# A graph network with experts: stores of blocks' rows and of the counts' digits issued by ScalarE instead of SyncE

## The chip, the cores and the metric

The kernel runs on one core of one Trainium2 chip. Its time is the device time of one execution in microseconds (us); the number compared is the median of the runs. Before the change that is 2838.51 us, from three runs between 2835.91 and 2842.87 us. The engines are called PE (TensorE), DVE (VectorE), ACT (ScalarE), POOL (GpSimd) and SP (SyncE, which only issues transfers and waits).

## The reference, cut to what matters

6250 nodes with 256 features pass through three layers of a graph network, each followed by a normalisation over all nodes, and then through a layer of 8 experts with top-1 routing. Cut to the part that the change touches:

```python
def gin(h, Wa, ba, Wb, bb):                       # one layer; 106250 edges (src, dst), sorted by dst
    agg = h + jax.ops.segment_sum(h[src], dst, num_segments=n)
    hid = jax.nn.relu(agg @ Wa + ba)
    return hid @ Wb + bb

h = bn(jax.nn.relu(gin(x, W1a, b1a, W1b, b1b)), g1, be1)
h = bn(jax.nn.relu(gin(h, W2a, b2a, W2b, b2b)), g2, be2)
h = bn(jax.nn.relu(gin(h, W3a, b3a, W3b, b3b)), g3, be3)
x = x + h
x = x + ffn(layernorm(x))                         # 8 experts, 256 -> 1024 -> 256
```

## The kernel before

Everything is written by hand: each engine has its own program, in order, and they meet at semaphores. The three layers are called run 0, run 2 and run 3 in the code (run 1 is a slow path that these inputs don't take).

**Slots.** A layer is cut into slots, numbered `s` in the code, and each engine's program walks over the same slots (`fast_first` and `fast_later`). In a slot one group of 512 edges is handled: POOL gathers their source rows with four indirect transfers (L952, into a ring of three groups), DVE makes one-hot matrices (L1951), PE sums the rows with them (L1459, L1461), ACT copies the sums out of PSUM (L1149, `copy_sums`), PE turns them (L1472) and DVE adds them to `agg` (L1967). Run 0 gathers 142 groups, runs 2 and 3 gather 108 each.

**The dense part.** The first edges are not gathered but multiplied: a matrix of counts (which node receives how often from which) times the rows of the layer before. It is consumed in tiles (`dense_tile`, L1561), in run 0 two tiles per slot from slot 34 to slot 133. Two tiles make a unit in run 0 (five in runs 2 and 3). For a unit SP loads its counts as bytes (`load_unit`, L733, `a_first<-a_dram`) and its rows (L737, `h_first<-h_dram`); ACT casts the counts (`cast_tile`, L1202) and PE multiplies. SP's ring of three units lets it issue a unit's loads two slots ahead of their use, as soon as ACT has cast (L732) and PE has used (L736) the unit that lay in the buffer before.

**The counts are built in run 0.** In windows of five slots PE counts edges (L1499, L1500), ACT takes the sums (L1163 to L1165), PE turns them, DVE cuts ten digits out (L2027) and ACT writes them as bytes into `stage8` (`keep_digit`, L1178). Every second window (24 in all) `stage8` is full and stored: 12 stores of 1600 KB (L765, `a_dram<-stage`), in the slot after the window's last digit. `stage8` is a single buffer, so the first digit of the next window waits for the landing (`after(act, a8_out, ...)`, L1177).

**Blocks.** When all sums of a block of 256 nodes are there, the block passes through the two matrices, at slot `b` of a table (`PLAN`): PE's first product at `b`, the second at `b`+1, turning at `b`+2 (L1386, L1400, L1412), with ACT's steps behind each. At `b`+2 ACT writes half of the block's rows (`mlp_rows_hi`, L1121, `row_out`) and DVE the other half (`mlp_rows`, L1898, which raises `u_read`). In slot `b`+3 the rows are stored to DRAM for the next layer (`store_rows`, L707, 512 KB). 23 blocks in run 0 and 23 in run 2 are planned so; two more per layer follow at the layer's end. In run 0, SP also fills a part of `dispatch_dram` with zeros behind each of the first eight stores (`zero_fill`, L746, 1032 KB).

All stores and loads named here are issued by SP, in this order within a slot of run 0: the block's store, the zero fill, the digits' store, the unit's loads. Each waits, in SP's program, for its own semaphore:

```python
sp.wait_ge(u_read, nth(run, n) + 1)                    # store_rows, L706
sp.wait_ge(digit_kept, (int(w) + 1) * DIGITS)          # digits, L764
sp.wait_ge(a_ready, tile_no(run, old))                 # load_unit, L732
sp.wait_ge(dense_done, tile_no(run, old))              # load_unit, L736
```

Of the kernel before, what the change touches and what calls it, by code (L numbers as in the profile page):

```python
# [18 lines left out]
P = 128  # L19
# [219 lines left out]
def gnn_moe_program(nc, t, out):  # L239

    with ExitStack() as ctx:
# [374 lines left out]
        def nth(run, n):  # L616
            return run * NBLOCKS + n
# [44 lines left out]
        slow_turned_at = bank[2][:, 0:D]  # L662
        slow_degs_at = bank[2][0:1, D:D + P]

        block = ctx.enter_context(nc.Block())


        @block.sync
        def _(sp):
# [29 lines left out]
            for rows_of in h_dram:  # L699
                for half in range(HALVES):  # L700
                    sp.dma_start(rows_of[NPAD:SRC_ROWS, half * D:(half + 1) * D], blank[0:SRC_ROWS - NPAD, 0:D]).then_inc(zero_rows, 16)

            def store_rows(run, n):
                idx, size, is_short = block_of(run, n)
                first = (idx - LAG) * NODES_B
                sp.wait_ge(u_read, nth(run, n) + 1)  # L706
                sp.dma_start(h_dram[LAYER_OF[run] + 1][first:first + size, :].rearrange("(c p) d -> p c d", p=P),  # L707
                             places(is_short)[2][:, :, :].bitcast(F32)).then_inc(short_out if is_short else rows_out, 16)

            def load_degs(run, n):  # L710
                idx, size, _ = block_of(run, n)
# [43 lines left out]
            with sp.Else():  # L755
                for s in range(SLOTS_END[0]):
                    if s - 3 in PLAN[0]:
                        n = ORDER[0].index(PLAN[0][s - 3])
                        store_rows(0, n)
                        if n < EXPERTS:  # L760
                            zero_fill(n)
                    w = (s - BUILD_AT - 12) / WIN_SLOTS
                    if w in range(1, WINDOWS, 2):
                        sp.wait_ge(digit_kept, (int(w) + 1) * DIGITS)  # L764
                        sp.dma_start(a8_dram[int(w) // 2].rearrange("j c n -> c j n"),  # L765
                                     stage8[:, :, :, :].rearrange("c j i n -> c j (i n)")).then_inc(a8_out, 16)
                    if s == DENSE_AT - 2:
                        sp.wait_ge(zero_rows, 16 * LAYERS * HALVES)
                        load_unit(0, 0)
                        load_unit(0, 1)  # L770
                    for u in range(2, units_of(0)):
                        if tile_slot(0, (u - 2) * UNIT[0]) == s:
                            load_unit(0, u)
                sp.wait_ge(deg_done, 2)
                sp.dma_start(deg_dram[:, 0:DEG_FROM].rearrange("o (w n) -> (o w) n", n=P), deg_low).then_inc(deg_out, 16)
                sp.dma_start(deg_dram[:, DEG_FROM:], deg_row[:, :]).then_inc(deg_out, 16)
                for n in (FULL - 1, FULL):
                    store_rows(0, n)
            sp.end_ifs()
            sp.wait_ge(deg_out, 32)  # L780

# [3 lines left out]
            with sp.If(later > 0):  # L785
                sp.wait_ge(turn[1], (GROUPS * CHUNKS + TILES) * SLOW_STEPS + 1)
                sp.dma_start(deg_dram, deg_full[:, :]).then_inc(deg_out, 16)
                for n in range(FULL + 1):
                    store_rows(1, n)
                sp.wait_ge(deg_out, 48)  # L790
            with sp.Else():
                skip(sp, 1, (rows_out, 16 * FULL), (short_out, 16))
# [5 lines left out]
            for run in range(2, RUNS):  # L798
                last = run == RUNS - 1
                with sp.If(later > 0):  # L800
                    for n in range(FULL - 1):
                        if not last:
                            store_rows(run, n)
                        next_degs(run, n)
                    if last:
                        sp.wait_ge(x_cleared, 1)
                        load_x([x_back] * len(X_PARTS))
                with sp.Else():
# [6 lines left out]
                    for s in range(SLOTS_END[run]):  # L815
                        for u in range(2, units_of(run)):
                            if tile_slot(run, (u - 1) * UNIT[run]) == s:
                                load_unit(run, u)
                        if s - 3 in PLAN[run]:
                            n = ORDER[run].index(PLAN[run][s - 3])  # L820
                            if not last:
                                store_rows(run, n)
                            next_degs(run, n)
                    if last:
                        sp.wait_ge(x_cleared, 1)
# [1 line left out]
                sp.end_ifs()  # L827
                for n in (FULL - 1, FULL):
                    if not last:
                        store_rows(run, n)  # L830
                        next_degs(run, n)


# [194 lines left out]
        def _(act):  # L1028
# [144 lines left out]
            def keep_digit(w, i):  # L1173
                d = w * DIGITS + i
                act.wait_ge(digit_ready, d + 1)
                if w % 2 == 0 and i == 0:
# [2 lines left out]
                                     digit[:, d % 2, :].rearrange("p (j n) -> p j n", n=P), ACT.Copy,  # L1179
                                     accum_out=found[:, d:d + 1]).then_inc(digit_kept, 1)  # L1180

            def build_turned(s):
                w, a = divmod(s - BUILD_AT - 7, WIN_SLOTS)
                if 0 <= w < WINDOWS and a < len(TURNS):
# [20 lines left out]
            def fast_first():  # L1205
                for s in range(SLOTS_END[0]):
                    build_turned(s)
                    if 0 < s <= slots_of(0):
                        copy_sums(0, s - 1)
                    mlp_steps(0, s)  # L1210
                    for t in tiles_in(0, s + 1):
                        cast_tile(0, t)
                    build_steps(s)

            def fast_later(run):
                for t in tiles_in(run, 0):
                    cast_tile(run, t)
                for s in range(SLOTS_END[run]):
# [4 lines left out]
                    if 0 < s <= slots_of(run):  # L1223
                        copy_sums(run, s - 1)
                    mlp_steps(run, s)

            def finish_layer(run):
                for step in (mlp_hid, mlp_u, mlp_rows_hi):
# [1165 lines left out]
```

## Time and profile before

| what | before |
|---|---|
| median of three runs | 2838.51 us |
| the profiled execution's own time | 2845.76 us |
| its span | 2844.0 us |
| granted TensorE clock, mean | 0.895 |
| run 0 / run 2 / run 3, dense part, about | 286 to 952 / 1019 to 1570 / 1661 to 2220 us |

The engines' busy times over the span, and the span in 40 slices of 71 us (digits are tenths; 9 is 90% or more):

```profile
PE 2344.5 (82%) x12546; PEld 1902.7 (67%) x12546; DVE 1315.2 (46%) x3010; ACT 1183.0 (42%) x2316; POOL 1718.3 (60%) x1680
PE   2566877889898678999999678999998773799998
ACT  3233544455456233444443133444443241364553
PEclk8578999899999889999999678999999765899999
DMA  6768999899899879999998369989897564233322
```

The dense part of run 0 is slices 5 to 13, run 2 is slices 15 to 22, run 3 slices 24 to 31. PEclk is the granted clock; DMA is the mean busy share of the 16 DMA engines. "Idle before" in the rows below is an engine's idle time directly ahead of an instruction, and the name behind the arrow is what ended it. SPq is SP's own queue: an issue of a transfer, or a wait in front of one.

### The profile page before, as it was taken

Reading aid. Unit: us, or ns where it says so; the run is one execution under the profiler, and the core shown is the slowest. Engines: PE = TensorE matmul, PEld = TensorE weight load, DVE = VectorE, ACT = ScalarE, POOL = GpSimd, SP = SyncE. Lnnn points to the kernel's source line nnn. Section 1 sums busy time; section 2 is a strip of 40 time slices with the busy share of each in tenths; the row PEclk is TensorE's granted clock in tenths of the full one; section 3 lists DMA queues with packets and bytes.
Section 4 is the critical chain, followed back from the end, with each engine's and each line's share of the span. In section 5 each row is a group of like instructions: output and inputs, shape, how many; then the busy total and the mean of one; then the engine's idle time right before and its main releaser. Section 6 shows DMA issues by size and latency. Waiting matters only on the chain.

```text
span 2844.0 us, 40687 instructions
## 1 busy us (share of the span) xinstructions
PE 2344.5 (82%) x12546; PEld 1902.7 (67%) x12546; DVE 1315.2 (46%) x3010; ACT 1183.0 (42%) x2316; POOL 1718.3 (60%) x1680
## 2 busy tenths in 40 slices
PE   2566877889898678999999678999998773799998
PEld 1344655656676557788787457788787572688887
DVE  5666665667676322222333222222223264476676
ACT  3233544455456233444443133444443241364553
POOL 3777666567677647777677347777777206234344
PEclk8578999899999889999999678999999765899999
DMA  6768999899899879999998369989897564233322
GB/s 210 234 193 241 316 304 298 281 302 317 302 311 334 260 252 329 315 340 334 316 326 277 124 246 328 316 308 313 306 319 237 168 233 138 85 112 104 106 93 45
DMA packets 297896, 708.99 MB, mean 249 GB/s; under 512 B 36035, under 2 KB 151820, under 8 KB 290009
## 3 DMA queue, kind: packets, MB, share of 16 engines
q0 software_dynamic: 123056, 394.64, 42.6%
q1 hardware_dynamic: 172458, 310.22, 31.5%
q8 instruction: 99, 1.62, 0.2%
q10 hardware_dynamic: 2176, 1.63, 0.2%
q14 instruction: 107, 0.88, 0.1%
HBM read 608.89 MB, written 95.15 MB: 248 GB/s over the span
## 4 chain that ended last, share of the span: by engine, by line
PE 46%; issue 5%; DVE 5%; POOL 4%; DMA 2%; ACT 1%; SPq 1%; DVEq 0%; POOLq 0%; ACTq 0%
PE bank L1561 20%; PE bank L1721 5%; PE bank L1459 4%; PE bank L1461 3%; PE bank L1386 3%; PE bank L1400 3%; POOL rows L952 2%; PE bank L1389 2%; PE bank L1699 2%; PE bank L1472 2%; POOL dispatch_dram L989 1%; PE bank L1619 1%; PE bank L1638 1%; DVE hmid_parts L2323 1%; DMA h_late<-h_dram 1%
## 5 line engine op out<-in xcount | busy, mean ns | idle before, releaser
L952 POOL DMA_INDIRECT rows<-h_dram,idx_cols x1432 | 1474.5, 1030 | 662.2 <-issue 414.1
L1561 PE MATMUL bank<-a_late,h_late 128*128 128x512 f32 x2400 | 604.5, 402 | 36.0 <-DMA h_late<-h_dram 30.7
L1561 PEld LDWEIGHTS bank<-a_late,h_late 128*128 128x128 f32 x2400 | 447.4, 191 | 138.0 <-issue 50.1
L1459 PE MATMUL bank<-rows,onehot 128*128 128x256 f32 (+1 forms) x1432 | 412.4, 317 | 144.3 <-issue 97.1
L1967 DVE TENSOR_TENSOR agg<-agg,bank 128x256 f32 x358 | 149.0, 416 | 725.1 <-PE bank L1472 720.6
L1459 PEld LDWEIGHTS bank<-rows,onehot 128*128 128x128 f32 x1432 | 289.4, 202 | 165.8 <-issue 159.7
L1149 ACT COPY partial<-bank 128x256 f32<-128x256 f32 (+1 forms) x358 | 133.5, 373 | 600.5 <-PE bank L1461 600.5
L1461 PE MATMUL bank<-rows,onehot 128*128 128x256 f32 x1432 | 381.8, 296 | 0.0
L1951 DVE TENSOR_TENSOR onehot<-iota,rel_cols 128x512 fp32r<-128x512 f32 x358 | 246.0, 688 | 201.4 <-PE bank L1461 194.8
L1202 ACT CAST a_late<-a_late 128x1024 fp32r<-128x1024 uint8 x300 | 303.4, 1049 | 14.8 <-issue 10.2
L1461 PEld LDWEIGHTS bank<-rows,onehot 128*128 128x128 f32 x1432 | 292.1, 204 | 0.2
L1561 PE MATMUL bank<-a_first,h_first 128*128 128x512 f32 x800 | 227.6, 430 | 57.8 <-DMA h_first<-h_dram 57.5
L1178 ACT ACTIVATE stage<-digit 128x640 uint8<-128x640 int32 x240 | 176.2, 735 | 230.6 <-DVE digit L2027 222.0
L1016 POOL DMA_INDIRECT out_dram<-region,numbers x64 | 84.2, 1316 | 235.8 <-DVE region L2311 202.4
L1561 PEld LDWEIGHTS bank<-a_first,h_first 128*128 128x128 f32 x800 | 156.7, 203 | 93.6 <-issue 42.0
L1721 PE MATMUL bank<-w_parts,hmid_parts 128*128 128x256 f32 (+1 forms) x1536 | 199.7, 289 | 0.0
L2019 DVE TENSOR_SCALAR src_hot<-iota,win_cols 128x640 bf16<-128x640 f16 x480 | 199.2, 437 | 0.0
L1499 PE MATMUL bank<-src_hot,dst_hot 128*128 128x320 bf16 x480 | 152.8, 330 | 51.8 <-ACT agg L1165 31.3
L1721 PEld LDWEIGHTS bank<-w_parts,hmid_parts 128*128 128x128 f32 (+1 forms) x1536 | 190.4, 191 | 1.1 <-issue 0.2
L1386 PE MATMUL bank<-agg,w_gnn 128*128 128x256 f32 x600 | 169.9, 418 | 7.1 <-DVE row_out L1898 7.0
L1699 PE MATMUL bank<-bufT_parts,w_parts 128*128 128x512 f32 (+1 forms) x768 | 174.3, 388 | 0.3 <-DVE bufT_parts L2287 0.3
L1699 PEld LDWEIGHTS bank<-bufT_parts,w_parts 128*128 128x128 f32 x768 | 145.4, 190 | 27.1 <-issue 0.7
(262 smaller groups left out, 3078.2 us busy)
## 6 DMA issues: line engine op xcount, KB each, us to landing
h_late<-h_dram SPq DMA_DIRECT2D x60, 1280.0 KB, 8.0
h_first<-h_dram SPq DMA_DIRECT2D x100, 512.0 KB, 8.4
a_late<-a_dram SPq DMA_DIRECT2D x60, 640.0 KB, 7.9
h_dram<-row_out SPq DMA_DIRECT2D x48, 512.0 KB, 4.8
rows<-h_dram,idx_cols POOLq DMA_INDIRECT x1432
a_dram<-stage SPq DMA_DIRECT2D x12, 1600.0 KB, 8.0
agg<-in_L_ffn_w_dram SPq DMA_DIRECT2D x16, 1024.0 KB, 5.4
a_first<-a_dram SPq DMA_DIRECT2D x100, 128.0 KB, 8.4
```

The lines of the kernel that those rows point to most:

```text
L952: pool.indirect_dma_start(row_slot(o)[:, c, 0:2 * D].bitcast(F32), None, h_dram[LAYER_OF[run]], bass.IndirectOffsetOnAxis(ap=idx_cols[:, c ...
L1178: nc.scalar.activation(stage8[:, :, i, w % 2 * P:(w % 2 + 1) * P], digit[:, d % 2, :].rearrange("p (j n) -> p j n", n=P), ACT.Copy, accum_ ...
L1202: nc.scalar.copy(a_of(run)[:, t % A_RING[run], :].rearrange("c (s n) -> c s n", n=NODES_B), a8_of(run)[:, q, :, t % UNIT[run], :]).then_in ...
L1386: ins = pe.matmul(to, wgt(run, 0, k, m), agg[:, k, idx * NODES_B:idx * NODES_B + size], start=(k == 0), stop=(run <= 1 and k == HALVES - 1))
L1459: pe.matmul(to[:, 0:width], onehot[:, o % 2, c, :], row_slot(o)[:, c, D:D + width], start=(c == 0), stop=False)
L1461: ins = pe.matmul(to[:, 0:D], onehot[:, o % 2, c, :], row_slot(o)[:, c, 0:D], start=False, stop=(c == CHUNKS - 1))
L1499: pe.matmul(bank[2][:, 0:QH], marks, hots[:, 0:QH], start=first, stop=last)
L1561: ins = pe.matmul(bank[per_half * m + w][:, :], h_of(run)[:, q, i, part * D + m * P:part * D + (m + 1) * P], a_of(run)[:, t % A_RING[run], ...
L1699: ins = pe.matmul(bank[q % 4][:, 0:cols], w_parts[:, 0, a, k * FF + f * P:k * FF + (f + 1) * P], bufT_parts[:, b, k, n * HALF_T * P:n * HA ...
L1721: ins = pe.matmul(bank[4 + c % 2][0:m, 0:D], hmid_parts[n][:, a, f, at:at + m], w_parts[:, 1, b, f * D:(f + 1) * D], start=(f == 0 and a + ...
L1951: dve.tensor_tensor(onehot[:, o % 2], iota[:, :].unsqueeze(1).to_broadcast([P, CHUNKS, P]), rel_cols[:, col:col + CHUNKS].unsqueeze(2).to_ ...
L2019: dve.tensor_scalar(src_hot[:, n % S_RING, 0:QS], iota16[:, :], win_cols[:, w % 2, 1, k:k + 1], win_cols[:, w % 2, 2, k:k + 1], ALU.is_equ ...
```

## The change

The rows' stores of planned blocks and the digits' stores move from SP's program to ACT's. In ACT's slot `s` of run 0 the digits' store stands behind the copy of the sums, and the block's store at the end of the slot, behind the digits. In run 2 the block's store is at the end of the slot. The conditions are the same (`u_read`, `digit_kept`), as are the slots. The stores of the two last blocks of a layer stay with SP, and so do the zero fills, which no longer have a store's wait ahead of them.

```diff
+        def store_rows(eng, run, n):
+
+            idx, size, is_short = block_of(run, n)
+            first = (idx - LAG) * NODES_B
+            eng.wait_ge(u_read, nth(run, n) + 1)
+            eng.dma_start(h_dram[LAYER_OF[run] + 1][first:first + size, :].rearrange("(c p) d -> p c d", p=P),
+                         places(is_short)[2][:, :, :].bitcast(F32)).then_inc(short_out if is_short else rows_out, 16)
...
                 for s in range(SLOTS_END[0]):
                     if s - 3 in PLAN[0]:
                         n = ORDER[0].index(PLAN[0][s - 3])
-                        store_rows(0, n)
                         if n < EXPERTS:
                             zero_fill(n)
-                    w = (s - BUILD_AT - 12) / WIN_SLOTS
-                    if w in range(1, WINDOWS, 2):
-                        sp.wait_ge(digit_kept, (int(w) + 1) * DIGITS)
-                        sp.dma_start(a8_dram[int(w) // 2].rearrange("j c n -> c j n"),
-                                     stage8[:, :, :, :].rearrange("c j i n -> c j (i n)")).then_inc(a8_out, 16)
...
                         if s - 3 in PLAN[run]:
                             n = ORDER[run].index(PLAN[run][s - 3])
-                            if not last:
-                                store_rows(run, n)
                             next_degs(run, n)
...
+            def store_digits(s):
+
+                w = (s - BUILD_AT - 12) / WIN_SLOTS
+                if w in range(1, WINDOWS, 2):
+                    act.wait_ge(digit_kept, (int(w) + 1) * DIGITS)
+                    act.dma_start(a8_dram[int(w) // 2].rearrange("j c n -> c j n"),
+                                  stage8[:, :, :, :].rearrange("c j i n -> c j (i n)")).then_inc(a8_out, 16)
...
                     if 0 < s <= slots_of(0):
                         copy_sums(0, s - 1)
+                    store_digits(s)
                     mlp_steps(0, s)
                     for t in tiles_in(0, s + 1):
                         cast_tile(0, t)
                     build_steps(s)
+                    if s - 3 in PLAN[0]:
+                        store_rows(act, 0, ORDER[0].index(PLAN[0][s - 3]))
...
                     mlp_steps(run, s)
+                    if s - 3 in PLAN[run] and run < RUNS - 1:
+                        store_rows(act, run, ORDER[run].index(PLAN[run][s - 3]))
```

What this does to the programs shows best in slots 51 and 52 of run 0. SP's program before, from the rows' load of slot 50 on (L733 and L737 are a unit's loads, L765 the digits, L707 a block's rows, L746 a zero fill):

```order
L737 DMA h_first<-h_dram 128x1024
L765 DMA a_dram<-stage_60 128x5x2560
L733 DMA a_first<-a_dram 128x2x512
L737 DMA h_first<-h_dram 128x1024
L707 DMA h_dram<-row_out 128x2x512
L746 DMA dispatch_dram<-blank 1024x1x258
L733 DMA a_first<-a_dram 128x2x512
L737 DMA h_first<-h_dram 128x1024
```

The same place in SP's program with the change (the loads are now L734 and L738, the zero fill L747):

```order
L738 DMA h_first<-h_dram 128x1024
L734 DMA a_first<-a_dram 128x2x512
L738 DMA h_first<-h_dram 128x1024
L747 DMA dispatch_dram<-blank 1024x1x258
L734 DMA a_first<-a_dram 128x2x512
L738 DMA h_first<-h_dram 128x1024
```

The digits' store and the block's store are gone; nothing but the zero fill stands between the loads of one slot and the next.

ACT's program before, from the last digits of slot 50 on; slot 51 begins with the cast that takes turned counts (L1171), slot 52 with the next L1171:

```order
L1178 ACTIVATE stage_60,route<-digit 128x5x128 x2
L1171 CAST agg<-bank 128x256
L1149 COPY partial<-bank 128x257
L1121 CAST row_out<-bank 128x2x256
L1202 CAST a_first<-a_first 128x512 x2
L1171 CAST agg<-bank 128x384
L1149 COPY partial<-bank 128x257
L1202 CAST a_first<-a_first 128x512 x2
L1178 ACTIVATE stage_60,route<-digit 128x5x128 x3
L1149 COPY partial<-bank 128x257
```

And with the change (every line number is 7 lower, L1202 has become L1203; L1180 is the digits' store, L670 the block's):

```order
L1171 ACTIVATE stage_60,route<-digit 128x5x128 x2
L1164 CAST agg<-bank 128x256
L1142 COPY partial<-bank 128x257
L1180 DMA a_dram<-stage_60 128x5x2560
L1114 CAST row_out<-bank 128x2x256
L1203 CAST a_first<-a_first 128x512 x2
L1164 CAST agg<-bank 128x384
L1142 COPY partial<-bank 128x257
L1203 CAST a_first<-a_first 128x512 x2
L1171 ACTIVATE stage_60,route<-digit 128x5x128 x3
L670 DMA h_dram<-row_out 128x2x512
L1142 COPY partial<-bank 128x257
```

The digits' store stands ahead of `row_out`'s cast in slot 51; the block's store stands behind the three digits of slot 52, the first of which (L1171, `stage_60`) waits for the landing of that same digits' store.

## Rows read from the trace of the kernel before

**Rows 1.** The profile's page, POOL's gathers (count | busy us, mean ns | idle, what ended it).

```profile
L952 POOL DMA_INDIRECT rows<-h_dram,idx_cols x1432 | 1474.5, 1030 | 662.2 <-issue 414.1
```

**Rows 2.** Waits of engines, 286 to 940 us (waited for: us in total, times, longest us).

```profile
POOL rows L952 <- PE bank L1461: 106.4, 51, 8.9
ACT a_first L1202 <- DMA a_first<-a_dram: 95.6, 25, 10.2
PE bank L1561 <- DMA h_first<-h_dram: 57.2, 16, 7.4
PEld bank L1561 <- ACT a_first L1202: 21.0, 6, 5.9
ACT stage L1178 <- DMA a_dram<-stage: 4.7, 1, 4.7
```

**Rows 3.** Waits of SP's queue, 286 to 940 us.

```profile
SPq L707 <- DVE row_out L1898: 143.7, 18, 16.0
SPq L765 <- ACT stage L1178: 103.6, 10, 17.2
```

**Rows 4.** Timeline of SP, 396 to 440 us (start us, us, what).

```profile
408.46 0.36 SPq L765 DMA_DIRECT2D a_dram<-stage  x1
408.92 0.47 SPq L733 DMA_DIRECT2D a_first<-a_dram  x1
...
412.18 0.51 SPq L707 DMA_DIRECT2D h_dram<-row_out  x1
412.73 1.48 SPq L746 DMA_DIRECT2D dispatch_dram<-blank  x1
414.31 6.88 SPq L733 DMA_DIRECT2D a_first<-a_dram  x1
```

**Rows 5.** Timeline of ACT, 396 to 420 us (in brackets: idle before).

```profile
397.55 1.15 ACT L1202 CAST a_first<-a_first 128x512 fp32r<-128x512 uint8 x2
...
411.64 0.38 ACT L1149 COPY partial<-bank 128x257 f32<-128x257 f32 x1
419.36 1.14 ACT L1202 CAST a_first<-a_first 128x512 fp32r<-128x512 uint8 x2 [7.34 <-DMA a_first<-a_dram]
```

**Rows 6.** Stretches: us, busy PE, PEld, DVE, ACT, POOL, clock, DMA share, GB/s.

```profile
310.70:890.60 579.90, 486.23 (x2710) 367.97 (x2709) 378.82 (x972) 302.08 (x764) 386.31 (x341) 0.94 0.91 302
890.60:916.50 25.90, 23.31 (x138) 17.95 (x137) 17.76 (x43) 17.11 (x44) 19.41 (x18) 1.00 1.03 378
```

**Rows 7.** The same view, seven stretches of five slots without a late load.

```profile
384.30:411.60 27.30, 26.77 (x162) 20.88 (x161) 20.45 (x55) 17.80 (x46) 21.81 (x19) 1.00 0.78 250
453.30:486.30 33.00, 29.70 (x169) 23.88 (x169) 23.21 (x60) 18.79 (x49) 23.39 (x21) 0.95 0.91 279
...
sum 210.10, PE 193.20 PEld 150.39 DVE 153.75 ACT 126.45 POOL 156.33; mean PE 27.60 PEld 21.48 DVE 21.96 ACT 18.06 POOL 22.33
```

**Rows 8.** SP's issue of rows L707: duration ns min/median/max; its landing.

```profile
L707 SPq DMA_DIRECT2D h_dram<-row_out x48: 359/364/512, 250.0 to 1656.3; - x48
...
DMA to landing us min/median/max: 2.8/4.8/13.9
```

**Rows 9.** Landing of the digits' stores, L765.

```profile
DMA to landing us min/median/max: 7.5/8.0/14.5
```

**Rows 10.** Landing of the zero fills, L746.

```profile
DMA to landing us min/median/max: 10.6/12.0/19.2
```

**Rows 11.** Timeline of ACT and DVE in run 2, 1156 to 1167 us.

```profile
1161.70 0.37 ACT L1149 COPY partial<-bank 128x256 f32<-128x256 f32 x1 [2.32 <-PE bank L1461]
1162.28 0.68 DVE L1898 TENSOR_TENSOR row_out<-bank,row_out 128x512 fp32r<-128x512 f32 x1
1166.05 0.38 ACT L1149 COPY partial<-bank 128x256 f32<-128x256 f32 x1 [3.03 <-PE bank L1461]
```

**Rows 12.** Timeline of ACT: last digit of a window, first of the next, 449 to 461 us.

```profile
450.65 0.38 ACT L1149 COPY partial<-bank 128x257 f32<-128x257 f32 x1
...
460.06 0.74 ACT L1178 ACTIVATE stage<-digit 128x640 uint8<-128x640 int32 x1 [3.58 <-DVE digit L2027]
```

More of the change, by code:

```diff
@@ L701, in _ @@
                     sp.dma_start(rows_of[NPAD:SRC_ROWS, half * D:(half + 1) * D], blank[0:SRC_ROWS - NPAD, 0:D]).then_inc(zero_rows, 16)
[L703 to L708, printed above, removed]
             def load_degs(run, n):
@@ L777, in _ @@
                 for n in (FULL - 1, FULL):
-                    store_rows(0, n)
+                    store_rows(sp, 0, n)
             sp.end_ifs()
@@ L788, in _ @@
                 for n in range(FULL + 1):
-                    store_rows(1, n)
+                    store_rows(sp, 1, n)
                 sp.wait_ge(deg_out, 48)
@@ L802, in _ @@
                         if not last:
-                            store_rows(run, n)
+                            store_rows(sp, run, n)
                         next_degs(run, n)
@@ L820, in _ @@
                             n = ORDER[run].index(PLAN[run][s - 3])
-                            if not last:
-                                store_rows(run, n)
                             next_degs(run, n)
@@ L829, in _ @@
                     if not last:
-                        store_rows(run, n)
+                        store_rows(sp, run, n)
                         next_degs(run, n)
```

## The prediction, made before the changed kernel was run

> **What bounds the kernel now.** The time is a sum over stages, so I read the slices first (table above) to see which stages have stores at all: run 0 and run 2. Run 3 stores nothing and can't change. Then I read the waits of each engine within run 0's dense part, because only there does a load come late. PE stands idle 57.2 us in 16 pieces for the rows of a unit, ACT 95.6 us in 25 pieces for its counts, and PE another 21.0 us for ACT's cast of such late counts [rows 2]. PE alone loses 57.2 + 21.0 = 78 us there.
>
> Why are the loads late? SP's own waits answer it: in the same stretch SP stands 143.7 us in front of blocks' stores (until DVE has written the rows) and 103.6 us in front of digits' stores (until ACT has kept the last digit) [rows 3]. A wait of SP costs nothing while no load is due. So I took one place and compared two clocks. The counts' buffer of the next unit is free when ACT has cast the unit before in it, at 397.55 + 1.15 = 398.7 us [rows 5]. The load is issued at 408.92, right behind the digits' store at 408.46 [rows 4]: 10 us late, by a wait that has nothing to do with it. The unit behind it meets the block's store (412.18) and the zero fill (412.73), and its issue, which began at 414.31, takes 6.88 us [rows 4]. ACT, ready for its cast at 411.64 + 0.38 = 412.0, starts it at 419.36, idle 7.34 us of that [rows 5]. That is the pattern: nearly all of the 25 waits stand behind a digits' store or a store with a zero fill. Stores without a fill, from slot 76 on, delay loads too, but ACT doesn't notice.
>
> **What a freed SP is worth.** The idle sums are no price by themselves, since what is idle may be made up. I cut the dense part at the copies of every fifth slot, from 310.7 to 890.6 us: 17 stretches of five slots in 579.9 us [rows 6]. Seven of them have no late load; they take 210.1 us together, between 27.3 and 33.0, mean 30.0 [rows 7]. The other ten take (579.9 - 210.1) / 10 = 37.0. If they go at the pace of the seven, the gain is 10 x 7.0 = 70 us. With the slowest of the seven as the pace it is 40 us, with the fastest 97. The 78 us of PE's idle time say the same. The gain per stretch cannot pass POOL: its four gathers per slot take (1474.5 + 414.1) / 1432 = 1.32 us each with the time between them [rows 1], 26.4 us per five slots, so 27.3 is already near the floor and 30.0 is not. The seven stretches also show the clock that comes with steady work, 1.00 in the fastest against 0.94 over all [rows 6, 7]; that is in the 70 already.
>
> **What the change adds.** Four things.
>
> 1. ACT issues 23 + 12 = 35 transfers in run 0. An issue takes SP 0.36 us [rows 8]; for ACT I take the same, 12.6 us in all. ACT is busy 302 of 579.9 us [rows 6], but its copy of the sums often follows its last digit at once, and queued behind ACT's issue are that copy and with it PE's next sums. I count half, 6 us; bounds 0 and 12.6.
>
> 2. The digits' store is now issued behind the next copy instead of right after the last digit, some 0.5 to 1 us later, and the first digit of the next window waits for its landing. In a window without such a store the copy ends at 450.65 + 0.38 = 451.0 and the first digit is kept at 460.06 [rows 12]: 9 us of room. The landing takes 8.0 us at the median, 14.5 at worst [rows 9]. ACT was once held by it for 4.7 us [rows 2]. I take 0.5 us for each of 11 windows, 5 us. Bounds: nothing, and 11 x (14.5 - 9.0) = 61 us. The value is near the lower end because the median is.
>
> 3. The zero fills (seven within the dense part) stay in SP's queue ahead of loads and land after 12.0 us, at most 19.2 [rows 10]. Without the wait ahead of them they start earlier, and the load behind gains the same room. I take 1 us each, 7 us; bounds 0 and 29 (the first rival).
>
> 4. ACT waits for `u_read`. In run 0 the store stands at the end of ACT's slot `b`+3, behind two or three digits, and DVE wrote the rows a slot earlier: no wait. In run 2 ACT's copy ends at 1161.70 + 0.37 = 1162.1 and DVE's rows at 1162.28 + 0.68 = 1163.0, so ACT waits 0.9 us and issues for 0.36. Behind it stand a cast of 1.05 us for the next slot and the copy at 1166.05, ahead of which ACT is idle 3.03 us [rows 11]. 1.3 us fits into that 23 times. Cost 0; at most 23 x 1.3 = 30 us if that idle time were gone. SP's waits cost nothing in run 2, as no load there is awaited after the first, so there is no gain either.
>
> Nothing changes in the two last blocks of a layer, and the blocks' rows are needed only when the next layer starts, so the later store (some 7 us) is hidden by the blocks behind it, except perhaps 1 us at each layer's end.
>
> **Sum.** -70 + 6 + 5 + 7 + 0 = -52 us. Against the profiled execution: 2845.76 - 52 = 2793.8. That execution lies 7.3 us above the median of the runs shown, which is what will be compared: 2838.5 - 52 = 2786.5, so 2787 us.
>
> **Rivals.**
>
> *The transfers, not the waits, make the loads late.* For: the stretch moves 302 GB/s at a DMA share of 0.91 [rows 6]; in 510 us instead of 580 it would be 343 GB/s, and the fills still stand ahead of loads. Of the 17 stores that SP issues there with a large transfer, ten are digits and seven are fills. If what stands behind fills stays late, 7/17 of the 70, 29 us, are lost instead of 7: gain 52 - 22 = 30, time 2808. Against: 378 GB/s were reached for 25.9 us [rows 6].
>
> *Only issue time is saved.* If all lateness came from the queue's transfers, which merely interleave differently, SP would save its 35 issues of 0.36 us [rows 8] and no more: 12.6 us, time 2826, and half of that may go back on ACT, to 2832. The wait of 10 us between rows 4 and 5 speaks against it. The Trainium skill, "DMA: Bandwidth & Descriptors", section "Issuing engines are not separate DMA queues", says that starting transfers from several engines saves only the sequencer's time to initiate them, usually small beside the transfer. By that rule the time would be this rival's. [...]
>
> *Slower: the digits' landing becomes ACT's wait.* Now the loads are on time and run beside the digits' 1600 KB instead of behind them. If each landing took the 14.5 us of the slowest one, ACT would stand 5.5 us in 11 windows, and what lies behind it is the digits' chain with DVE and the copy of the sums: 61 us in place of 5. With all of point 1 (12.6) and of the fills (29) the sum is -70 + 61 + 13 + 29 = +33, time 2871. It decides for slower from a landing of about 12 us in every window if the fills cost their 29. For: one landing of 14.5 happened while a fill ran. Against: the median of 8.0 [rows 9].
>
> *Faster than forecast: POOL's floor.* If all 17 stretches went at 27.3 us, they would take 464, a gain of 116 - 18 = 98 us, time 2741. Against: five of the seven undisturbed ones don't.
>
> **Chances.** Forecast 0.66 (its own range 2767 to 2806: pace of the slowest free stretch with few costs, or all costs small), transfers 0.13, issue time alone 0.08, slower 0.07, floor 0.06. A change of 0.3%, 8.5 us, is about what the measurement can tell from none. Half of "issue time alone" falls within that. So faster 0.66 + 0.13 + 0.04 + 0.06 = 0.89, same 0.04, slower 0.07. The range for 8 in 10 is 2762 to 2830: it takes in the transfers' rival and most of issue time, and leaves out the floor and the slower case.
>
> **What would show it.** In the profile after: PE's wait for `h_first` and ACT's for `a_first` in run 0 fall from 57.2 and 95.6 us to under 15 and 25, and what is left stands behind zero fills. SP no longer waits in front of L707 within run 0's slots, only at L732 and L736. ACT's wait for `a_dram<-stage` rises from 4.7 us to 5 to 15. The run 0 part, 310.7 to 890.6 us, shrinks by 50 to 60 us. Run 2 and run 3 keep their length within 2 us. I am wrong in the main step if the waits of rows 2 vanish and run 0 doesn't shorten (another engine took over), and in the first if the loads are issued on time and still land late.

## The result: faster, but by a third of the forecast

| | before | changed |
|---|---|---|
| median of 12 runs each | 2835.87 us | 2817.89 us |
| ratio of the runs, 95% interval | | 0.9932 (0.9914 to 0.9951) |
| span of the profiled execution | 2844.0 us | 2816.5 us |

The change saves 0.68%, 18 us by the medians' difference; in a second comparison on another chip the ratio was 0.9918 (0.9886 to 0.9950). The forecast was 52 us, and 2817.89 lies inside the range of 2762 to 2830 but far from 2787. The sign was right, the size was not: the measured gain is about a third of the forecast one.

First the steps that came true. These are four of the longest waits of the changed kernel's engines from 286 to 940 us, the stretch of [rows 2] (lines have moved: L1567 is the dense product, L1203 the cast, L1171 the keeping of a digit, L1505 the counting of edges):

```profile
PEld bank L1505 <- DVE src_hot L2025: 109.3, 106, 8.8
ACT stage L1171 <- DMA a_dram<-stage: 71.0, 7, 14.1
PE bank L1505 <- DVE src_hot L2025: 52.3, 46, 8.5
DVE digit L2033 <- ACT stage L1171: 42.9, 8, 9.6
```

PE's wait for `h_first` has fallen from 57.2 us to 2.6 and its wait for ACT's cast, 21.0 us before, is gone [rows 2]. ACT's wait for late counts has fallen from 95.6 us to 2.0 (8.3 in a second trace of the changed kernel):

```profile
  DMA a_first<-a_dram: 2.0, 3
```

SP's own queue, same stretch, now waits only for what its loads need, not for a store's data [rows 3]:

```profile
SPq L738 <- PE bank L1567: 331.6, 96, 10.3
SPq L733 <- ACT a_first L1203: 199.4, 73, 11.5
```

And here is what took its place: ACT stands 71.0 us in seven pieces, the longest 14.1, in front of the first digit of a window until the digits' store before it has landed. It was one piece of 4.7 us. PE's counting in turn stands longer for DVE's one-hot matrices: 109.3 and 52.3 us above, where the kernel before had these two rows:

```profile
PEld bank L1499 <- DVE src_hot L2019: 72.2, 99, 3.5
PE bank L1499 <- DVE src_hot L2019: 16.6, 43, 1.9
```

The landing itself has become slower. The first row is the issue by ACT, 12 times; the second the time to landing, which was 7.5/8.0/14.5 [rows 9]:

```profile
L1180 ACTq DMA_DIRECT2D a_dram<-stage x12: 366/366/379, 216.2 to 916.7; - x12
DMA to landing us min/median/max: 7.6/13.1/18.6
```

The same place as in [rows 4, 5], after. First ACT: the digits' store at 391.84, and then the next digit:

```profile
391.84 0.37 ACTq L1180 DMA_DIRECT2D a_dram<-stage  x1
...
395.28 1.15 ACT L1203 CAST a_first<-a_first 128x512 fp32r<-128x512 uint8 x2
409.87 0.74 ACT L1171 ACTIVATE stage<-digit 128x640 uint8<-128x640 int32 x1 [13.44 <-DMA a_dram<-stage]
```

SP, which no longer waits for that store, puts a zero fill and three pairs of loads beside it (the third `h_first` load comes at 402.7):

```profile
386.68 0.79 SPq L747 DMA_DIRECT2D dispatch_dram<-blank  x1
388.38 0.37 SPq L734 DMA_DIRECT2D a_first<-a_dram  x1
391.70 0.32 SPq L738 DMA_DIRECT2D h_first<-h_dram  x1
393.99 0.37 SPq L734 DMA_DIRECT2D a_first<-a_dram  x1
396.48 0.32 SPq L738 DMA_DIRECT2D h_first<-h_dram  x1
396.89 0.43 SPq L734 DMA_DIRECT2D a_first<-a_dram  x1
```

DVE cannot cut a third digit until ACT has kept one (two buffers), and PE's counting waits for DVE's next one-hot, which stands behind that digit:

```profile
401.26 0.43 DVE L2025 TENSOR_SCALAR src_hot<-iota,win_cols 128x640 bf16<-128x640 f16 x1
410.73 0.49 DVE L2033 TENSOR_SCALAR digit<-agg 128x640 int32<-128x640 int32 x1 [9.04 <-ACT stage L1171]
```

```profile
403.21 0.30 PE L1506 MATMUL bank<-src_hot,dst_hot 128*128 128x322 bf16 x1
411.64 0.45 PE L1505 MATMUL bank<-src_hot,dst_hot 128*128 128x320 bf16 x1 [8.12 <-DVE src_hot L2025]
```

A landing at 409.8, ACT at 409.87, DVE at 410.73, PE at 411.64: a wait of ACT's reaches PE within 2 us, and PE loses 8.12 us. Before, ACT lost 7.34 us at this place for a late load [rows 5]. One wait was traded for another.

Whether the landing is slowed by company shows in the stretches while it lasts (us, busy PE, PEld, DVE, ACT, POOL, clock, DMA share, GB/s). After, for the store at 391.84 and for the first store of all, beside which no load runs:

```profile
391.84:409.80 17.96, 10.31 (x62) 7.15 (x60) 8.32 (x21) 3.87 (x9) 13.20 (x12) 0.95 1.05 373
216.20:223.80 7.60, 4.47 (x31) 3.33 (x29) 5.00 (x13) 1.34 (x4) 6.08 (x6) 0.96 0.98 336
```

The same queue needs 7.6 us where it is alone with the gathers and 18.0 where loads and a fill run beside it, at a DMA share of 1.05 and 373 GB/s. So it is not ACT's queue in itself that is slow: the store shares the DMA engines with what else is in flight. In the kernel before, loads were issued close to the store as well, 0.5 and 1.0 us behind it, but on the same queue and behind it, and in the 11 us ahead of it SP's wait had kept all loads away. That store, at 408.46, landed within 9.6 us:

```profile
408.46:418.06 9.60, 7.41 (x48) 5.26 (x46) 8.08 (x21) 2.79 (x7) 7.77 (x7) 1.00 0.97 320
```

With the change a fill stands 5.2 us ahead of the store and loads 3.5 and 0.1 us ahead, on another queue. The fill is still in flight when the store starts (no fill of this run landed within 10.6 us), and so is the last load. The Trainium skill, "DMA: Bandwidth & Descriptors", section "Issuing engines are not separate DMA queues", says that transfers started by different engines end up on the same 16 DMA engines and interleave. The trace agrees with that half of the rule (373 GB/s shared, 18.0 us instead of 7.6); the other half, that only issue time is saved, it does not bear out here, since 95.6 us of ACT's waits became 2.0.

Where the time went, by the stretches of [rows 6]. Between the copies of slots 36 and 121 the kernel before takes 579.9 us, the changed one 555.8 (555.9 in the table below, from unrounded times, and 556.1 in a second trace). The whole stretch after:

```profile
309.70:865.50 555.80, 477.92 (x2709) 367.98 (x2709) 377.31 (x972) 302.33 (x763) 385.82 (x342) 0.94 0.92 315
```

The seven stretches of five slots without a late load went from 30.0 to 30.5 us each, the other ten from 37.0 to 34.2. Those ten, of the changed kernel, in one sum:

```profile
sum 342.30, PE 281.36 PEld 214.75 DVE 223.65 ACT 175.72 POOL 228.40; mean PE 28.14 PEld 21.48 DVE 22.36 ACT 17.57 POOL 22.84
```

Run 2 from the copy of its first slots and run 3 moved by less than 4 us between copies 141 and 357 (609.5 to 605.6 and 631.9 to 633.7 us). A second trace of the changed kernel has 611.6 and 633.3 us, so this is within what two traces differ by: nothing was won or lost there, as forecast.

### The profile page after: what moved, and what is told of

Read it like the earlier page. It is cut to its first block, busy times and chain, and to the rows that moved or that the text cites. A ratio compares the mean times of both kernels' runs of the same rounds, so it can differ in the third digit from the quotient of the medians.

```text
span 2816.5 us, 40687 instructions
## 1 busy us (share of the span) xinstructions
PE 2334.0 (83%) x12546; PEld 1899.4 (67%) x12546; DVE 1313.4 (47%) x3010; ACT 1186.1 (42%) x2316; POOL 1722.0 (61%) x1680
## 3 DMA queue, kind: packets, MB, share of 16 engines
q1 hardware_dynamic: 152074, 266.44, 27.5%
## 4 chain that ended last, share of the span: by engine, by line
PE 47%; issue 5%; DVE 5%; POOL 4%; DMA 2%; ACT 1%; SPq 0%; DVEq 0%; POOLq 0%; ACTq 0%
PE bank L1567 20%; PE bank L1727 5%; PE bank L1465 4%; PE bank L1467 3%; PE bank L1392 3%; PE bank L1406 3%; PE bank L1395 2%; POOL rows L945 2%; PE bank L1705 2%; PE bank L1478 2%; POOL dispatch_dram L982 1%; PE bank L1625 1%; PE bank L1644 1%; DVE hmid_parts L2329 1%; DMA h_late<-h_dram 1%
## 5 line engine op out<-in xcount | busy, mean ns | idle before, releaser
L1567 PE MATMUL bank<-a_late,h_late 128*128 128x512 f32 x2400 | 606.6, 403 | 36.8 <-DMA h_late<-h_dram 31.5
L1567 PEld LDWEIGHTS bank<-a_late,h_late 128*128 128x128 f32 x2400 | 448.4, 192 | 139.3 <-issue 50.8
L1203 ACT CAST a_late<-a_late 128x1024 fp32r<-128x1024 uint8 x300 | 303.2, 1049 | 35.7 <-DVE row_out L1904 12.5
L1171 ACT ACTIVATE stage<-digit 128x640 uint8<-128x640 int32 x240 | 176.6, 736 | 299.4 <-DVE digit L2033 223.1
L1505 PE MATMUL bank<-src_hot,dst_hot 128*128 128x320 bf16 x480 | 149.7, 324 | 80.7 <-DVE src_hot L2025 54.5
L1567 PE MATMUL bank<-a_first,h_first 128*128 128x512 f32 x800 | 211.6, 406 | 2.6 <-DMA h_first<-h_dram 2.6
L1567 PEld LDWEIGHTS bank<-a_first,h_first 128*128 128x128 f32 x800 | 146.8, 190 | 31.3 <-issue 3.2
## 6 DMA issues: line engine op xcount, KB each, us to landing
a_dram<-stage ACTq DMA_DIRECT2D x12, 1600.0 KB, 13.1
```

The costliest lines, as they stand in the source:

```text
L1171: nc.scalar.activation(stage8[:, :, i, w % 2 * P:(w % 2 + 1) * P], digit[:, d % 2, :].rearrange("p (j n) -> p j n", n=P), ACT.Copy, accum_ ...
L1203: nc.scalar.copy(a_of(run)[:, t % A_RING[run], :].rearrange("c (s n) -> c s n", n=NODES_B), a8_of(run)[:, q, :, t % UNIT[run], :]).then_in ...
L1505: pe.matmul(bank[2][:, 0:QH], marks, hots[:, 0:QH], start=first, stop=last)
L1567: ins = pe.matmul(bank[per_half * m + w][:, :], h_of(run)[:, q, i, part * D + m * P:part * D + (m + 1) * P], a_of(run)[:, t % A_RING[run], ...
```

## The experiments

Theory after the result: the late loads are gone and were worth what was forecast, but the digits' landing, slowed by those same loads, gives back more than half. Rivals: ACT's issues and waits for stores eat the gain wherever they are; or run 0 has a pace of its own, set by the DMA engines, that no order of stores can beat. Of each variant the table gives the ratio to the kernel before on the same chip, and from its trace the stretch between the copies of slots 36 and 121, with its ten and seven parts. Two traces of one kernel differ by a few us there (502.5 and 507.0 us for one of them), so steps of under 5 us in these columns are not read.

| kernel | ratio (95%) | slots 36 to 121 | each of ten | each of seven | ACT waits for digits' landing, 286 to 940 us | ACT waits for late counts |
|---|---|---|---|---|---|---|
| before | 1 | 579.9 | 37.0 | 30.0 | 4.7 | 95.6 |
| the change | 0.9932 (0.9914 to 0.9951) | 555.9 | 34.2 | 30.5 | 71.0 | 2.0 |
| rows only on ACT | 0.9906 (0.9872 to 0.9941) | 552.4 | 33.9 | 30.6 | none listed | 80.1 |
| digits only on ACT | 0.9933 (0.9902 to 0.9964) | 569.3 | 35.4 | 30.7 | 17.7 | 54.0 |
| change, loads held behind digits | 0.9862 (0.9824 to 0.9899) | 537.3 | 32.4 | 30.5 | 27.3 | 12.6 |
| change, digits in two parts, one count | 0.9777 (0.9742 to 0.9812) | 523.7 | 30.6 | 31.2 | 18.9 (rows' and other steps) | 5.5 |
| before, digits in two parts | 0.9921 (0.9893 to 0.9949) | 558.8 | 34.3 | 30.9 | none listed | 77.1 |
| change, two parts, two counts | 0.9772 (0.9743 to 0.9801) | 515.0 | 30.5 | 30.0 | none listed | 12.5 |
| the same, fills ahead of run 0 | 0.9750 (0.9715 to 0.9785) | 502.5 | 29.1 | 30.1 | none listed | none listed |

### Rows only

```diff
+                    w = (s - BUILD_AT - 12) / WIN_SLOTS        # back in SP's slot, ahead of the loads
+                    if w in range(1, WINDOWS, 2):
+                        sp.wait_ge(digit_kept, (int(w) + 1) * DIGITS)
+                        sp.dma_start(...).then_inc(a8_out, 16)
...
-                    store_digits(s)
```

> Only the blocks' rows are stored by ScalarE; the digits' stores are back in SyncE's program at their old place. Theory (the digits on a queue of their own share the DMA engines with loads that are now on time, so their landing slows from 8.0 to 13.1 us and holds ScalarE at its single buffer): with digits ahead of the loads in SyncE's queue again, the median landing is 7.5 to 10 us and ScalarE's wait for it under 15 us (71 with both moved); SyncE waits some 100 us in front of digits' stores again, and the casts wait 30 to 55 us for late counts, all behind digits. About 2810 us (2803 to 2820), that is no worse than with both moved. Rival (ScalarE's time for issues and waits in front of them is what eats the gain, wherever the transfer is): most of that time is the rows' 23 issues, so this stays at 2818 or above and the landing doesn't matter.

Measured: ratio 0.9906, landing 7.5/8.1/9.9 us. The waits:

```profile
ACT a_first L1208 <- DMA a_first<-a_dram: 80.1, 19, 10.4
PE bank L1571 <- DMA h_first<-h_dram: 46.9, 18, 7.9
```

The landing is fast again, as the theory says, and the time is no worse than with both moved. It is fast although loads are issued right behind it on SP's queue: of the store at 537.66 the next loads stand 0.5 and 1.0 us behind, and it landed in 8.0 us. Whether their place behind it in one queue protects it, or only that no load was issued in the 11 us ahead of it, no run separates. The gain being intact speaks against the first rival, since 46 of the 58 issues are still on ACT. But late counts cost 80.1 us of ACT's waits, more than the 30 to 55 expected. Taking away the rows' wait removed 15.5 of 95.6 us, though the stretch fell by 27.5; so idle sums were a poor guide to how the lateness divides between digits and rows.

### Digits only

The digits on ACT, the rows of blocks on SP as before (the diff of the change without its `store_rows` lines).

> Only the digits' stores are issued by ScalarE; the blocks' rows are back in SyncE's program. Theory: the loads behind blocks' stores with a zero fill come late again (casts wait 30 to 50 us), and the digits' landing is slow where loads are on time, 10 to 13 us at the median, ScalarE waiting 30 to 60 us for it. Both costs together: 2825 to 2842 us, about the kernel before. Rival (issue time on ScalarE): 12 issues are few, the time is below 2818.

Measured: ratio 0.9933, landing median 8.9 us, ACT's wait for it 17.7 us, late counts 54.0 us. The time is the changed kernel's, better than expected (landing 10 to 13 us, ACT's wait 30 to 60). The rival asked for a time below 2818 us; 0.9933 of the two medians before (2835.87 and 2838.51) is 2817 and 2820 us, so this run does not decide against it. I had counted both costs in full; but where the rows' wait still holds loads back, the landing stays quick, so the second cost was a quarter of what the change shows. The two costs exclude each other in part, which is the theory's own mechanism, and I had not carried it through.

### The loads held behind the digits

```diff
+                    w = (s - BUILD_AT - 13) / WIN_SLOTS        # the slot after a digits' store
+                    if w in range(1, WINDOWS, 2):
+                        sp.wait_ge(a8_out, 16 * (int(w) // 2 + 1))
```

> The change, and SyncE holds its loads of the slot after a digits' store until these have landed. Theory (loads beside the digits slow their landing): one pair of loads fewer or two beside them, landing back to 8 to 11 us at the median, ScalarE's wait for it 10 to 30 us instead of 71; the held loads come up to 8 us later, of 14 to 17 us of room, so casts wait under 20 us. 2795 to 2810 us. Rival (the landing is slow for another reason, the gathers or the queue itself): landing stays at 13 us and more, SyncE's hold makes loads late on top, 2825 us or more.

Measured: ratio 0.9862, landing 7.6/8.9/16.4 us, ACT's wait for it 27.3 us. SP's queue and the landing:

```profile
SPq L734 <- DMA a_dram<-stage: 130.4, 9, 19.9
DMA to landing us min/median/max: 7.6/8.9/16.4
```

This is the run that shows the cause of the slow landing: nothing about the store was changed, only the loads beside it, and its median went from 13.1 to 8.9 us. Two landings stayed slow, 15.7 and 16.4 us (18.0 and 18.6 in the change), and these are the two with a zero fill issued 5.2 us ahead, which this run leaves in its place; all others took 7.6 to 9.8 us. So loads and fills each slow the store. The first of the two:

```profile
389.89 0.54 SPq L747 DMA_DIRECT2D dispatch_dram<-blank  x1
395.05 0.37 ACTq L1183 DMA_DIRECT2D a_dram<-stage  x1
410.80 0.74 ACT L1174 ACTIVATE stage<-digit 128x640 uint8<-128x640 int32 x1 [11.16 <-DMA a_dram<-stage]
```

SP stands 130.4 us more and the kernel is 0.7% faster than the change: the held loads cost little, as ACT waits 12.6 us for counts in all.

### The digits in two parts

Digits 0 to 5 of a window are kept two slots before the last ones. Storing them then takes the landing off the next window's first digit without a byte more or less.

```diff
-                w = (s - BUILD_AT - 12) / WIN_SLOTS
-                if w in range(1, WINDOWS, 2):
-                    act.wait_ge(digit_kept, (int(w) + 1) * DIGITS)
-                    act.dma_start(...).then_inc(a8_out, 16)
+                for back, lo, hi in ((10, 0, LOW_DIGITS), (12, LOW_DIGITS, DIGITS)):      # LOW_DIGITS = 6
+                    w = (s - BUILD_AT - back) / WIN_SLOTS
+                    if w in range(1, WINDOWS, 2):
+                        act.wait_ge(digit_kept, int(w) * DIGITS + hi)
+                        if lo > 0:
+                            act.wait_ge(a8_out, 32 * (int(w) // 2) + 16)
+                        act.dma_start(... [:, :, lo * NODES_B:hi * NODES_B], stage8[:, :, lo:hi, :] ...).then_inc(a8_out, 16)
...
-                if w % 2 == 0 and i == 0:
-                    after(act, a8_out, 16 * (w // 2))
+                if w % 2 == 0 and i == LOW_DIGITS:
+                    after(act, a8_out, 32 * (w // 2))
```

> Both stores on ScalarE as in the change, but a pair of windows' digits is stored in two parts: digits 0 to 5 two slots earlier, 6 to 9 at the old place. The first digit of the next window then needs only the first part's landing, two slots older, and digit 6 the second's, two slots later than now. Same bytes. Theory: ScalarE's wait for the landing falls from 71 us to under 10, the late loads stay gone, and the ten stretches of five slots with a digits' store go from 34.2 us to about 30 to 31: 35 to 45 us less than with the change, 2775 to 2785 us. Rival (the DMA engines' throughput, not the wait for one landing, sets the pace of run 0 once the loads are on time): the wait vanishes, but loads or gathers come late instead and the time stays within 8 us of 2818.

Measured: ratio 0.9777, by far the largest step. The ten stretches take 30.6 us, as the undisturbed seven do. ACT's wait ahead of digits is gone; what is left is the wait in front of issuing the second part, since both parts share one count:

```profile
ACT row_out L1115 <- DMA a_dram<-stage: 13.5, 2, 9.5
ACT fm L1089 <- DMA a_dram<-stage: 5.4, 2, 3.2
```

The rival of a DMA-bound pace falls as a reason for the change's 555.9 us: the loads are about as much on time as in the change, the same bytes move, and it is 32 us faster in this stretch. It may bind next: the DMA share in the stretch has gone from 0.92 to 0.98.

### The kernel before with digits in two parts

The same split, all stores left on SP, each part with its own count.

> The kernel before, all stores on SyncE, with only the digits' store in two parts (0 to 5 two slots earlier, each part with a count of its own). Theory (the split helps only because the landing had become ScalarE's wait, which it is not in the kernel before, 4.7 us): no gain; SyncE now stands before two digits' stores per pair of windows, and loads behind the first are late too: 0 to 15 us slower than before. Rival (the split is a gain of its own, and the run with split digits says nothing of the change): 20 us faster or more.

Measured: ratio 0.9921, a gain of 22 us by the ratio, where I expected none; the rival (a gain of its own, 20 us or more) came true. ACT never waited for the landing in this kernel, so that is not what the split gave here.

```profile
SPq L770 <- ACT stage L1186: 176.1, 20, 18.9
ACT a_first L1210 <- DMA a_first<-a_dram: 77.1, 25, 10.7
PE bank L1569 <- DMA h_first<-h_dram: 34.1, 15, 9.1
```

SP waits more (176.1 us for digits against 103.6), yet PE waits less for rows (34.1 against 57.2). The late loads now stand behind a store of 640 KB instead of 1600 in the same queue; the landing of these second parts is 5.1 us at the median (the profile has none for the first parts). That this is the reason is an argument from the trace, not tested by itself. What the run does settle: the split's gain in the previous run can't all be booked to the change. Split alone gives 21 us in the stretch, the change alone 24, both together 65 (579.9 to 515.0, with two counts). Of the 41 us that the split takes off the changed kernel, some 20 come only when the stores are on ACT; the other 21 may have another source there, as no load stands behind the digits in SP's queue any more.

### Two counts

The second part no longer waits for the first one's landing (each counts on its own semaphore).

> The change with the digits in two parts, each with a count of its own, so that ScalarE no longer waits for the first part's landing ahead of issuing the second (19 us of waits in the run with one count). Theory: these 19 us are on ScalarE's path like the 71 were, which cost about their own length less what is made up: 5 to 15 us less than the run with one count, ratio to before 0.972 to 0.976. Rival (the engines' own pace, 30.0 us per five slots, is reached already): ratio 0.978, no further gain.

Measured: ratio 0.9772 against 0.9777, the same within the intervals. The expected 0.972 to 0.976 was missed; the rival, no further gain, fits. The stretch is 515.0 against 523.7 us and the 18.9 us of waits are gone, but the runs don't tell the two apart. The ten stretches of this kernel in one sum, 30.5 us each:

```profile
sum 305.10, PE 273.84 PEld 206.99 DVE 223.38 ACT 176.41 POOL 229.88; mean PE 27.38 PEld 20.70 DVE 22.34 ACT 17.64 POOL 22.99
```

The landing of its second parts, the only ones for which the profile has one, is 4.7/11.2/18.3 us, nearly as slow as in the change although they are of 640 KB instead of 1600. It costs nothing: nobody waits for it.

```profile
DMA to landing us min/median/max: 4.7/11.2/18.3
```

The whole stretch of this kernel, to be set beside the one before [rows 6]:

```profile
308.80:823.80 515.00, 466.08 (x2710) 356.66 (x2709) 377.15 (x972) 303.55 (x763) 390.81 (x341) 0.98 0.98 342
```

The same 2710 matmuls keep PE busy 466.08 us instead of 486.23, at a granted clock of 0.98 instead of 0.94. So up to 20 of the 65 us are shorter matmuls and not shorter waits, as the prediction had said of its 70; in two traces of the changed kernel it is 8 and 12 us.

### The zero fills elsewhere

All eight issued ahead of run 0's slots; then, in another variant, one per slot at the end of run 2.

> As the run before it, and all eight zero fills are issued ahead of run 0's slots, where the DMA engines have room (share 0.7), not among the loads. Theory (fills ahead of loads cost little once SyncE isn't blocked; forecast 7 us for seven): 3 to 10 us less than with split digits alone. Rival (fills steal bandwidth from the dense part; its digits' landing was 18.0 and 18.6 us where a fill was issued 5 us earlier against 15 to 16 without): 10 to 20 us less. Rival (the fills hurt where they now are, beside the first gathers): the early slots get longer by 5 us or more and nothing is won.

> The change with digits in two parts (a count each), and the eight zero fills issued one per slot at the end of run 2's slots, where gathers and loads have ended and the DMA share is 0.3 to 0.4. Theory (fills in the dense part of run 0 cost it some 13 us, 515.0 to 502.5 us between the copies of slots 36 and 121; ahead of run 0 they cost the first slots 8): both are saved, ratio to before 0.969 to 0.973, some 10 us less than with fills among the loads. Rival (the fills now stand in front of the layer's last two blocks' stores in SyncE's queue, and the next layer waits for those): the gap between the layers grows by 10 to 20 us and the gain is gone, ratio 0.977 or more.

> The run with split digits and all fills ahead of run 0, as a yardstick beside the one before on the same chip: ratio 0.972 to 0.978.

Measured: early 0.9750 (0.9715 to 0.9785) and, again on another chip, 0.9733 (0.9710 to 0.9756); late 0.9747 (0.9725 to 0.9770), which can't be told from the second early run, taken on the same chip. With the fills in their old place it was 0.9772. The ten stretches go from 30.5 us to 29.1 and 29.5 (early, two traces) and 29.5 (late), that is 10 to 14 us in these ten. The whole stretch shrinks from 515.0 to 502.5 and 507.0 (early) and 507.8 us (late), 7 to 13 us, where the forecast had 7. The gain by the ratios is only 0.2 to 0.4%, and the intervals overlap with the run before. With the early fills the copy of slot 36 comes at 316.7 and 313.4 us instead of 308.8, so part of the gain is paid ahead of the dense part, though two traces of the change differ by 4 us there as well. The early fills' first expectation, 3 to 10 us less, fits by the medians; their first rival, 10 to 20 us less, fits the stretch only in part. For the late fills 0.969 to 0.973 was expected and missed; their rival's longer gap between the layers didn't come either (70.2 us between the last copy of run 2 and the first of run 3, 70.4 without them), and where the gain went stays open.

### The change again

> The changed kernel itself, as a yardstick beside the next three on one chip. A ratio to the kernel before of 0.991 to 0.995, some 18 us, with ScalarE held 60 to 80 us by the digits' landing.

Measured: ratio 0.9918, ACT's wait for the landing 71.9 us, landing 7.5/12.7/19.7 us. As expected.

## Why the forecast was wrong in size

**What made the loads late**, right. SP's waits in front of stores did; freed, SP issues the loads on time and ACT's 95.6 us for late counts became 2.0.

**The gross gain, 10 x 7.0 = 70 us**, right in size as far as the runs show it. The change hides it, but with the landing out of the way the ten stretches went from 37.0 to 30.5 us: 65 us, and the seven others stayed at 30.0. One reserve: the split gives 21 us in the stretch even with the stores on SP, so the 65 are measured for the change and the split together and not for the change alone.

**Point 1, ACT's issues, 6 us**, not contradicted: an issue takes ACT 0.366 us, and the seven undisturbed stretches grew by 3.6 us in all, which is within what two traces differ by.

**Point 2, the digits' landing, 5 us**, is the step that failed. It was priced with the landing of the kernel before, 8.0 us at the median, on the ground that "the value is near the lower end because the median is". But that median was measured in a kernel in which SP's wait kept the loads away from the store, and the change removes just that. The landing became 13.1 us at the median and ACT's wait 71.0 us, where 5 to 15 were forecast. The ten stretches take 34.2 us instead of the 30.5 they have with the split: 37 us, for 5 forecast.

Two other readings check that price. Holding the loads, without any split, took 19 us off the stretch (555.9 to 537.3) with two landings still slow, so it is at least about that. And it can be added up from the landings: where the landing is quick, the next digit is kept 8.8 to 11.5 us after the store's issue (runs with digits only and with loads held), so the room of 9 us was about right and part of the 71.0 us ACT would have waited for DVE anyway; the seven landings that held ACT (12.1 to 18.6 us) lie 0.8 to 9.9 us beyond it, 43 us in all, an estimate from these traces. The bound of 61 us held in time lost, though the landings went beyond the 14.5 us it was built on (18.6). I had named the mechanism as the slower rival ("now the loads are on time and run beside the digits' 1600 KB instead of behind them") and gave it 0.07; it came, in part. Its turning point, a landing of about 12 us in every window, holds only with the fills' full 29 us and ACT's full 12.6 us for issues. The median landing was 13.1 us, but only seven windows of the dense part held ACT, and neither of those two costs showed in full, so the kernel still gained.

**Point 3, the fills, 7 us**: right in size as far as the runs show it, 7 to 13 us in the stretch by the runs without them there. But those runs have the digits split, and the fills also slow the digits' landing (second parts 11.2 us at the median, 8.6 and 8.3 with the fills early), which this point did not price.

**Point 4, ACT's wait for `u_read`**, right: run 2 kept its length, 609.5 us before and 605.6 and 611.6 in two traces after, between the last copy of run 0 and the last of run 2.

**The sum** with the measured terms, in the stretch from slot 36 to 121, where 50 to 60 us were forecast: -65 + 37 + 4 = -24 us. That it meets the difference of the two traces, 579.9 - 555.9, proves nothing, since all three terms are differences of the same ten and seven stretches; the two readings above, 19 and 43 us, are what is independent.

**The other rivals.** "Only issue time is saved" gave at most 12.6 us. The change by itself exceeds that narrowly (14 to 24 us by its interval); with the digits split as well the stretch alone gives 65 us. "The transfers make the loads late" fell: in the changed kernel, with its fills still in SP's queue, ACT waits 2.0 us for counts in the dense part. POOL's floor was not reached; the best variants stand at 29.1 us per five slots against 26.4.

The best version found is the change with the digits in two parts and the fills outside run 0's dense part: 0.973 to 0.975 of the kernel before.

## What to carry to other kernels

A latency measured in the kernel before holds only in that kernel's company: if a change sets other transfers free, price every wait for a landing again, with those transfers beside it. When a store leaves an in-order queue, ask who waits for its landing and how many steps it has for that; if the answer is a single buffer and one slot, split the store or store earlier before moving it. And a two by two of variants (each half of a change alone, a remedy with and without the change) was what showed that the parts neither add up nor stand alone.

## What the runs showed of the hardware

Stores of 1600 KB from the same queue landed in 7.6 us with only gathers beside them and in up to 18.6 us with loads and a fill beside them, while the DMA engines moved 373 GB/s in one such stretch at a share of 1.05. With the loads held back and a fill issued 5.2 us ahead it was 15.7 and 16.4 us. In the run with rows only, where loads stand from 0.5 us behind it on its own queue, it was at most 9.9 us. Issued from ACT a digits' store costs 0.366 us of its queue, from SP 0.360.

The blocks' stores land no faster from ACT. Of the changed kernel's 46 such issues the first trace has no landing at all; the second one has them, for L670 with the four stores left on SP, and they compare with 2.8/4.8/13.9 before [rows 8]:

```profile
L670 ACTq DMA_DIRECT2D h_dram<-row_out x46: 366/366/398, 261.9 to 1618.8; - x46
DMA to landing us min/median/max: 2.8/5.1/10.8
```
